# Loading the first two feed-forward weight pieces of each group at the end of the group before

## The edit

Pieces 0 and 1 of a group leave the group's own loop. For group 0 they are loaded before the group starts, and for each later group after the last quantised piece of the group before is stored, and so ahead of the wait for that group's outputs.

```diff
--- before.py
+++ after.py
@@ -1142,6 +1142,11 @@
                 sp.dma_start(w_raw[:, f % 2, 0].rearrange("p (c n) -> p c n", c=DC), w1[f]).then_inc(w_loaded[f % 2], 16)
                 sp.dma_start(w_raw[:, f % 2, 1], w2[:, f]).then_inc(w_loaded[f % 2], 16)
 
+            def load_ff(m, f):
+
+                await_count(sp, ff_ready, m * QPER + max(f - 1, 0))
+                sp.dma_start(ff_src[:, f % 2], ff_v[m][f]).then_inc(ff_loaded[f % 2], 16)
+
             def macro(m, first=False, last=False):
                 if not first:
                     sp.wait_ge(out_ready, START + m * MT)
@@ -1150,17 +1155,17 @@
                 for f in range(FT):
                     if first and f + 2 < FT:
                         load_weights(f + 2)
-                    if f < QPER:
-
-
-                        await_count(sp, ff_ready, m * QPER + max(f - 1, 0))
-                        sp.dma_start(ff_src[:, f % 2], ff_v[m][f]).then_inc(ff_loaded[f % 2], 16)
+                    if 2 <= f < QPER:
+                        load_ff(m, f)
                     if f == 1 and not last:
                         sp.wait_ge(turned, START + m * MT + MT)
                         sp.dma_start(y_t[:], y_v[m + 1]).then_inc(y_loaded, 16)
                     if 1 <= f <= QPER:
                         sp.wait_ge(ff_ready, START + m * QPER + f)
                         sp.dma_start(ffq_v[m][f - 1], ff_dst[:, (f - 1) % 2]).then_inc(ff_stored[(f - 1) % 2], 16)
+                if not last:
+                    load_ff(m + 1, 0)
+                    load_ff(m + 1, 1)
 
             sp.dma_start(id_t[:], ident).then_inc(loaded, 16)
             load_weights(0)
@@ -1169,6 +1174,8 @@
             load_weights(1)
             sp.dma_start(b2_t[:], b2.to_broadcast([P, D])).then_inc(loaded, 16)
             sp.dma_start(r_t[:], r_v[0]).then_inc(r_loaded, 16)
+            load_ff(0, 0)
+            load_ff(0, 1)
             macro(0, first=True)
             with looped(nc, sp, 1, NM - 1) as m:
                 macro(m)
```

## The computation

```python
x = x + xattn(layernorm(x), ctx, ...)
x = x + attn(layernorm(x), ...)       # ends in: y = gelu(y @ w1 + b1) @ w2 + b2
x = x + ffn(layernorm(x), w_gate, w_up, w_down)

def fp4_quant_dequant(x):             # blocks of 16 along the last dim
    scale = max(abs(xb)) / 6.0
    idx = searchsorted(_MID, abs(xb / scale))
    return _GRID[idx] * sign(xb) * scale
```

## Baseline

| | |
|---|---|
| time, median of 3 runs | 3845.05 us (3843.35 to 3849.64) |
| profiled execution: time | 3844.87 us |
| profiled execution: span | 3843.1 us |
| mean granted clock of TensorE | 0.972 |
| TensorE (PE) matmuls busy | 3597.2 us, 94% |
| VectorE (DVE) busy | 1698.0 us, 44% |
| ScalarE (ACT) busy | 1100.5 us, 29% |
| GpSimd (POOL) busy | 2014.5 us, 52% |

### Its profile

One profiled execution on the slowest core, in us unless ns is written; L12 is line 12 of the kernel. 1 busy time (PEld: TensorE's weight loads), 2 busy tenths in 40 slices (PEclk: granted clock), 3 DMA queues, 4 the chain that ended last, 5 costly groups with the idle time before them and its releaser, 6 DMA issues. The chain is left out here.

```text
span 3843.1 us, 75662 instructions
## 1 busy us (share of the span) xinstructions
PE 3597.2 (94%) x31956; PEld 2671.5 (70%) x31956; DVE 1698.0 (44%) x2489; ACT 1100.5 (29%) x1249; POOL 2014.5 (52%) x1157
## 2 busy tenths in 40 slices
PE   6899999999999999999999999939995899959999
PEld 5566776777777767767777777637774677748887
DVE  4323222222222232231222223357884866658997
ACT  2133333333333333333333333331111322221111
POOL 0366876867667667758667676413442400013332
PEclk9899999999999999999999999979997999979999
DMA  3110110100110101101001101020112322230000
GB/s 127 55 37 24 41 39 18 51 32 26 40 43 23 42 32 34 42 15 51 32 26 47 36 26 40 7 95 31 52 49 77 115 78 78 68 113 17 22 22 17
DMA packets 83944, 174.85 MB, mean 45 GB/s; under 512 B 7248, under 2 KB 43728, under 8 KB 74448
## 3 DMA queue, kind: packets, MB, share of 16 engines
q1 hardware_dynamic: 83088, 169.38, 13.1%
q10 hardware_dynamic: 576, 1.12, 0.1%
HBM read 136.66 MB, written 33.82 MB: 44 GB/s over the span
## 5 line engine op out<-in xcount | busy, mean ns | idle before, releaser
L460 DVE TENSOR_REDUCE x_maxima<-x_scores 128x4 f32<-128x2048 f32 x256 | 586.7, 2292 | 1707.8 <-PE x_scores L543 1707.8
L66 PE MATMUL x_proj<-x_ctx,x_wk 128*128 128x512 f32 x3072 | 770.3, 400 | 31.0 <-DVE x_pick L498 31.0
L66 PE MATMUL x_proj<-x_wv,x_ctx 128*128 128x512 f32 x3072 | 775.2, 400 | 0.0
L66 PEld LDWEIGHTS x_proj<-x_wv,x_ctx 128*128 128x128 f32 x3072 | 556.8, 188 | 247.5 <-issue 91.1
L66 PEld LDWEIGHTS x_proj<-x_ctx,x_wk 128*128 128x128 f32 x3072 | 559.4, 188 | 238.5 <-issue 94.5
L308 POOL TENSOR_TENSOR x_pairs<-x_probsT 128x1024 f32<-128x1024 f32 x240 | 570.9, 2379 | 265.6 <-ACT x_probsT L419 259.2
L419 ACT ACTIVATE x_probsT<-x_scores 128x2048 f32<-128x2048 f32 x256 | 481.7, 1882 | 211.7 <-PE x_scores L557 161.3
L409 ACT ACTIVATE x_k<-x_proj,x_bk 128x512 f32<-128x512 f32 x256 | 175.9, 687 | 637.1 <-PE x_proj L66 637.1
L413 ACT ACTIVATE x_v<-x_proj 128x512 f32<-128x512 f32 x256 | 153.0, 598 | 698.7 <-PE x_proj L66 698.7
L371 POOL TENSOR_TENSOR x_ctx<-x_ctx_raw,x_ctx 128x2048 fp32r<-128x2048 f32 x64 | 294.9, 4608 | 5.0
L543 PE MATMUL x_scores<-x_k,x_q_max 32*128 32x512 f32 x2048 | 291.9, 640 | 2.4 <-DVE x_maxima L460 2.4
(11 more groups left out here) (195 smaller groups left out, 3893.7 us busy)
## 6 DMA issues: line engine op xcount, KB each, us to landing
x_ctx_raw<-in_ctx SPq DMA_DIRECT2D x64, 1024.0 KB, 5.0
m_ff_src<-in_w_ff SPq DMA_DIRECT2D x44, 192.0 KB, 2.5
wq_ff<-m_ff_dst SPq DMA_DIRECT2D x44, 192.0 KB, 1.9
m_w_raw<-in_w SPq DMA_DIRECT2D x32, 256.0 KB, 3.1
q_x<-in_x SPq DMA_DIRECT2D x16, 256.0 KB, 3.4
q_all<-q_q_out SPq DMA_DIRECT2D x16, 256.0 KB, 2.3
x_q_max<-q_all SPq DMA_DIRECT2D x16, 256.0 KB, 6.5
x_q<-q_all SPq DMA_DIRECT2D x16, 256.0 KB, 2.7
```

Source lines behind the costliest of these rows:

```text
L66: mm = pe.matmul(out, lhs[a], rhs[b], start=first and n == 0, stop=last and n == 2)
L460: dve.tensor_reduce(maxima[:, c, cols(g, HG)], scores[:], AX.X, ALU.max).then_inc(maxed, 1)
```

## Expected

TensorE bounds the feed-forward groups, save for standstills at three boundaries. Stalls of 17.0 us plus slow matmuls of 6.2 us make 23.2; less about 1.5 leaves 21.7, so 3845.05 falls to about 3823 us, range 3817 to 3830.

## Measured

| | before | after |
|---|---|---|
| time, median of 8 runs | 3845.83 us (3843.27 to 3849.64) | 3832.06 us (3829.96 to 3835.48) |
| profiled execution: time, span | 3844.87, 3843.1 us | 3835.48, 3833.7 us |
| mean granted clock of TensorE | 0.972 | 0.973 |

The account below looks back on a forecast made before the run.

Parts of the forecast that it names:

- the 22 us forecast: Whole kernel: 23.2 us of boundary losses less about 1.5 us, leaving a gain of 21.7 us.
- The bound and what the change removes: Feed-forward group boundaries: TensorE idles as VectorE awaits the first weight piece; early loads have it in memory some 20 us ahead.
- The price of the boundaries: Three group boundaries: stalls of 17.0 us plus slow matmuls of 6.2 us, together 23.2 us.
- The step that failed: Boundary of [rows 1]: quantising from about 3182.9 takes 5.28 us, low half ready at 3188.9, before TensorE asks at 3189.05.
- the 1.5 us set aside for what remains: Taken off the gain for small waits at blocks 1 and 2 and two loads moved ahead at the stage's start.
- The rival: Boundaries: GpSimd's residual adds (5.00 us) hold up quantising, stalls return nearly whole, about 3844 us; within 0.2% given 0.05.
- The two loads placed ahead at the stage's start: Feed-forward stage's start: two loads now come ahead of others; their cost shares the 1.5 us taken off.

## Looking back

### Why the prediction was right on the stall and wrong on its replacement

The kernel became 13.8 us faster, from 3845.8 to 3832.1 us, because TensorE's stalls at the three boundaries between groups shrank from 17.0 to 7.6 us and the slow matmuls behind them from 6.2 to 5.0 us over their usual time. In one pair of profiles that is 10.7 us; the starts of the groups give 10.3. The rest of the 22 us forecast is missing because VectorE's quantising, now early, runs beside GpSimd's adds and is held up by them; this keeps 12.5 us of stalls and slow matmuls.

- **The bound and what the change removes: right.** The prediction said that TensorE stands still at three group boundaries because VectorE waits for the first weight piece before it makes the low half of hidden block 1. In the kernel after, VectorE's waits for that load (6.27, 6.13 and 5.68 us) are gone at all three boundaries, and the groups behind the boundaries take 95.0 to 95.7 us where they took 98.6 to 99.1.
- **The price of the boundaries: right.** It was put at 23.2 us, 17.0 of stalls and 6.2 of matmuls at a slower clock. With the early loads and with GpSimd's adds moved to a later point of the group, all of it went: the kernel took 3821.7 us, 24 us less than before, and the three groups together 23.1 us less (273.38 against 296.44).
- **The step that failed: "quantising took 5.28 us there [...], so the low half starts near 3188.2 and is ready 0.68 us later", and with it the 1.5 us set aside for what remains.** Both durations were read where VectorE worked almost alone: in the kernel before it sat waiting for the load while GpSimd did most of its four residual adds (3185.64 to 3190.64 us). Once the load is early, the quantising runs through the adds. The piece now took 7.30 us (3180.51 to 3187.81) and the low half 1.75 us: 9.05 where the prediction had 5.96, and its margin to TensorE was under 0.2 us. The 3.1 us came out as a stall of 2.85 us, and slow matmuls behind it cost 1.7 us more. Over the three boundaries 12.5 us remained where 1.5 were set aside; with the adds moved away, next to nothing remained.
- **The main cause of the missing gain: the contention of VectorE with GpSimd's adds.** Beside the adds, a VectorE operation with two inputs in SBUF takes 1.4 to 1.9 us instead of 0.56 to 0.69. By the rows of the profile it takes back 12.5 us of the 23.2, and leaves 10.7. This is shown, not only argued: with the adds alone moved to after the quantising, the changed kernel fell from 3832.1 to 3821.7 us; with the adds doubled it rose to 3839.7 us; and the same move without the early loads did nothing (3844.4 against 3845.3 us). Transfers are ruled out as the cause: VectorE kept its usual times while 346 GB/s moved and the adds were away, and was slow beside the doubled adds while no transfer ran.
- **The rival was named and mis-sized.** The prediction gave the adds as the strongest way to no gain, "by 5.0 us plus the slow matmuls, about 7 us each", and then put nothing of it into the sum. The truth lay between. At the second boundary seven of the piece's ten operations had started before the adds began, at 3183.04 us; the last three and the low half lost about 1 us each, 4 us in all. That is 3.1 us over the 5.96 of the prediction, which already held 0.9 us of the same loss. With the slow matmuls it cost about 4.2 us at each boundary. The rows to doubt were in the trace before, and they had the price. Within the 5.28 us an operation on 24 columns (L1055) took 1.06 us, just until an add ended, and 0.18 us in the next piece. And near the end of the first group, where the adds of that group run beside a low half, this took 1.87 us instead of 0.69:

```profile
3067.85 1.87 DVE L1240 TENSOR_TENSOR m_hT<-m_hf,m_hT 128x512 fp32r<-128x512 f32 x1 [4.87 <-ACT m_hT L1215]
3067.86 3.01 POOL L1192 TENSOR_TENSOR m_r<-m_r,m_b 128x512 f32<-128x512 f32 x2
...
3189.61 1.06 DVE L1055 TENSOR_SCALAR m_ff_scale<-m_ff_scale 128x24 f32<-128x24 f32 x1
...
3195.48 0.18 DVE L1055 TENSOR_SCALAR m_ff_scale<-m_ff_scale 128x24 f32<-128x24 f32 x1
```

- **The two loads placed ahead at the stage's start: no price seen.** From the stage's first transfer to the first output the profiled executions took 124.88 us before and 124.99 after. Other kernels with the same early loads had 122.9 and 121.1 us, so this one pair of profiles does not settle a price of a microsecond or two.

The Trainium skill has a rule for this, in "SBUF — State Buffer", section "Who interferes with whom": a VectorE instruction with two SBUF inputs, or one in a two-port mode, contends with a GpSimd instruction that reads SBUF; for the two-port modes it adds that whoever issues first keeps the shared ports for the whole instruction. The traces agree: scalar_tensor_tensor went from 0.56 to 1.53 us and, with the adds doubled, tensor_scalar from 0.36 to 1.32 us (the trace does not name its mode), while a tensor_reduce that ran during an add kept 0.54 us, as the same section has it. The section also says that transfers never contend with a compute engine; with 346 GB/s moving and the adds away, VectorE's operations kept their 0.56 us.

### What to carry to other kernels

A duration read from a trace holds for the company it was measured in. When a change removes a wait, list what other engines were doing during that wait, because the work that now starts earlier runs beside it. If a stalled engine's chain has only tenths of a microsecond of slack, look for GpSimd work in the new window and move it to where VectorE has slack; one wait was enough here, and it brought the other half of the gain.

### What the runs showed of the hardware

- The two streams of instructions that contended here took turns one by one. VectorE's operations followed each other every 1.57 us (3183.24, 3184.81, 3186.38), and four of GpSimd's adds took 5.97 us together against 5.00 where VectorE mostly waited. With the adds doubled, where each add has a row of its own, the starts alternate: VectorE at 3091.46, 3093.07 and 3094.43, GpSimd at 3092.58 and 3094.14. The cost to VectorE was 0.9 to 1.1 us for each of the slowed operations in these rows, and hardly depended on how short the operation is: 0.36 us became 1.32, 0.56 became 1.53, and 0.69 became 1.75.
- Most stalls at the boundaries cost more than their length, and not in proportion. Idle 5.82 us were followed by twelve matmuls in 4.83 us, 5.05 by 5.44, 2.85 by 4.61 and 1.78 by 4.62, where 2.92 us is usual. But with the adds doubled 1.71 us were followed by 3.04 and 1.78 us by 3.02, at a granted clock of 1.00. So a stall of 1.78 us had the slow matmuls once and once not, and no run shows what decides it. Shortening a stall by 0.8 us without removing it gained 0.2 us; removing it gained both parts.
- What stays open: executions of one kernel differ by 10 us and more (3838.17 to 3848.47 in one of them, 3840.36 to 3851.03 in the kernel before), and the 13.8 us between the medians is 3.4 more than the 10.3 found in one pair of profiles. In the profiles the groups behind the boundaries hardly vary where the boundaries don't: the kernel before and the same with its adds moved agree within 0.3 us in each group. The stretch from the stage's first transfer to its first output, in which the first group runs, takes 121.1 to 125.0 us from one kernel to the next. Part of that is the slow matmuls again: such a set (4.5 to 4.6 us) follows two of the stalls there in the kernel after, one in the kernel before (with its adds moved, too), and none in the changed kernel with its adds moved or doubled. Part of the spread probably lies there, but no run isolates it.
